# One more order for the expert stage: spreads, weights and hidden turns later, the last unit's mixes together

## The chip, the cores and the metric

One core of a Trainium2 chip runs the whole program. The time is the device time of one execution in microseconds; of the kernel before there are three: 1216.82, 1216.94 and 1217.85 us, median 1216.94. The engines have their own instruction queues and run beside each other: TensorE (PE, and PEld for its weight loads), VectorE (DVE), ScalarE (ACT), GpSimd (POOL) and SyncE (SP), which issues DMAs.

## What is computed

Input x has 2 sequences of 1024 rows of 256 values. First comes grouped-query attention with 16 heads of 128 and 4 key groups, rotary positions and a causal mask, then `x = layernorm(x + attention)`. The second part is a soft mixture of 16 experts with 128 slots each, and it is where the change lies:

```
x_ln = layernorm(x) * gamma + beta          # rows of one sequence
logits = unit(x_ln) * scale @ unit(mu)      # 1024 rows x (16 experts x 128 slots)
dispatch = softmax(logits over the 1024 rows, per slot)
combine  = softmax(logits over the 16 * 128 slots, per row)
h        = gelu((dispatch.T @ x_ln) @ W1 + b1)
out      = combine @ (h @ W2 + b2)
x        = layernorm(x + out)
```

## The kernel before

`plan_experts` writes the order of the whole expert stage out by hand. It returns one list of items, and each engine walks that list in the same order and issues the instructions of the items that are its own. An item therefore stands in every queue behind all items that come before it in the list; what makes it wait is the semaphores of the items it reads from, or whose buffer it takes over.

The loop `for s in range(total + 3)` goes over steps, one expert of one sequence each (s = 0 to 31; 16 and up are the second sequence). Four experts are a unit; `u, j = divmod(s, 4)`. Unit `v = u - 1` is the one whose results are worked off while unit u is made, so unit v's second half is in steps 4v + 4 to 4v + 6, and in the steps after. Units are v = 0 to 7; 7 is the last (`last_unit`) and has no logits beside it. Names of the items, with the engine in brackets:

- logits [TensorE, L1627]: 12 matmuls for one expert, all rows; top [VectorE, L1988 and L1990]: the maximum; exp [ScalarE, L1844]: exponentials of the logits; keep [ScalarE, L1855]: the logits copied, for the combine weights; run [VectorE, L2001]: the running maximum over experts, which needs keep; inverse [VectorE, L2024].
- turn [TensorE, L1637]: transposes of the exponentials in two halves, copied out by turned_a [ScalarE, L1778] and turned_b [VectorE, L2007] into dispatch; wide_inverse [TensorE, L1647]; gather [TensorE, L1676] and gathered [VectorE]; fold [TensorE, L1660] with folded_a [ScalarE, L1770] and folded_b [VectorE, L2016].
- peaks [TensorE, L1715], peak, wide [TensorE, L1724], widened_a and widened_b: the maximum of a unit, as a row; shift [GpSimd, L2181, in the last unit half of it VectorE, L2071]: kept logits minus that maximum; weight [ScalarE, L1883]: their exponential.
- gelu [ScalarE, L1865] with its own table load; hidden_turn [TensorE, L1684]: its transpose, which takes a bank of `turned`; hidden_taken [VectorE, L2055]: the copy out of it.
- mix [TensorE, L1706, and L1702 for the row sums, n = 2]: hidden slots times weights, item `(v, half, n)`; n = 0 and 1 need weights 2n and 2n + 1, n = 2 needs all four. mix_hi [ScalarE, L1890] and mix_lo [VectorE, L2064, L2061] split the result. `thin` puts the three items of one or more mixes.
- spread [TensorE, L1735 and six matmuls of L1738]: 128 rows of the output, item `(v, t)`, t = 0 to 7. t below 4 needs the mixes of half 0, the rest those of half 1. combine [VectorE, L2098 in the first unit of a sequence, else L2102] adds it to what the units before gave. finish and stats_3 [VectorE, L2108, L1926, L1928] end a row tile; vary_3, std, inv_3, normal_a (L1793, ScalarE) and store end the sequence.

Banks of PSUM are shared in turn: `small` (2 banks: gather, fold, mix), `turned` (2 banks: turn, turn_unit, peaks, wide, wide_inverse, hidden_turn), `spread` (2 banks, by t). A fill of `small` or `turned` waits until the fill two before it has been copied out:

```python
n = turned_at[item]
if n >= 2:
    kind, *which = turned_fills[n - 2]
    ...
    if kind == "hidden_turn":
        pe.wait_ge(done["hidden_taken"], which[0] + 1)
```

and a spread waits for the combine two before it:

```python
if count(kind, *which) > 2:
    pe.wait_ge(done["combine"], count(kind, *which) - 2)
```

Of the kernel before, what the change touches and what calls it, by code (L numbers as in the profile page):

```python
# [1088 lines left out]
def plan_experts(sequences, experts, tiles):  # L1089
# [9 lines left out]
    def put(*items):  # L1099
        plan.extend(items)  # L1100
# [4 lines left out]
    def deviations(b):  # L1105
        put(("inv_1", b), ("std", b, "twice"), ("inv_2", b), ("offsets", b))

    def thin(v, half, *parts):
        for n in parts:
            put(("mix", v, half, n), ("mix_hi", v, half, n), ("mix_lo", v, half, n))  # L1110

    def hidden_turned(v):
        put(("hidden_turn", v), ("hidden_taken", v))

    def spread(v, ts):
        if 0 <= v < units:
            for t in ts:
                put(("spread", v, t), ("combine", v, t))
                if v == units - 1 and t < 4:
                    finish(sequences - 1, (t,))  # L1120

    def finish(b, ts):
        for t in ts:
            put(("finish", b, t), ("stats_3", b, t))
# [12 lines left out]
    def fold(u, i):  # L1137
        if u < units and u % 4:
            put(("fold", u, i), (taker(i), u, i))
# [8 lines left out]
    def taker(i):  # L1148

        return "folded_b" if i in (0, 3) else "folded_a"  # L1150
# [42 lines left out]
    for s in range(total + 3):  # L1193
        u, j = divmod(s, 4)
        v = u - 1
        live, ahead = s < total, s + 1 < total
        ripe = 0 <= v < units
        change = s == experts - 1 and sequences > 1
        changed = s == experts and sequences > 1
        last_unit = v == units - 1  # L1200
# [20 lines left out]
            inverse(s // 2)  # L1221
        if ahead and not change:
            put(("top", s + 1))
        if j == 0 and ripe:
            hidden_turned(v)
        if ripe and j == 2 and not last_unit:
            spread(v, (0, 1))
        if j == 3:
            split_mu(s + 3)
        if s == 11 and sequences > 1:  # L1230
# [13 lines left out]
                put(("keep", s + 1))  # L1244
        if s == 6 and sequences > 1:
            put(("vary", 1), ("std", 1, "rows"))
        if ripe and j < 2 and not last_unit:
            put(*[("weight", v, 2 * j + k) for k in range(2)])
        if j in (1, 3) and live:
            put(("gather", s // 2))  # L1250
        if j == 1 and live:
# [26 lines left out]
        if j == 0 and live:  # L1278
            if u == 0:
                fold(1, 0)  # L1280
                fold(1, 1)
            if u == 1:
                fold(2, 0)
        if last_unit and j == 2:
            thin(v, 1, 0)
            spread(v, (0,))
            thin(v, 1, 1)
            spread(v, (1,))
        if s == total + 2 and sequences > 1:
            put(("inv_3", 0, 0))  # L1290
            for half in range(2):
# [9 lines left out]
            turn_units(1, (2, 3))  # L1301
        if ripe and j == 2 and not last_unit:
            thin(v, 1, 1, 2)
            spread(v, (2,))
        if last_unit and j == 2:
            thin(v, 1, 2)
            spread(v, (2, 3))
        if j == 0 and last_unit:
            put(*[("weight", v, k, 0) for k in range(4)])
        if j == 0:  # L1310
            spread(v - 1, (6, 7))
        if j == 0 and last_unit:
            thin(v, 0, 0)
            put(("weight", v, 0, 1), ("weight", v, 1, 1))
            thin(v, 0, 1)
            put(("weight", v, 2, 1), ("weight", v, 3, 1))
            thin(v, 0, 2)
        if s == 6 and sequences > 1:
            deviations(1)
        if s + 4 < total:  # L1320
# [46 lines left out]
def experts(nc, shared, y_sb, raw_mu, mu_loaded, mu_d, w1_d, b1_d, w2_d, b2_d, out_d):  # L1367
# [11 lines left out]
    WIDE = D + 2  # L1379
    assert S == P and KT == 2 and E == 16 and TILES == 8  # L1380
    plan = plan_experts(B, E, TILES)
    kinds, at = {}, {}
    for item in plan:
# [849 lines left out]
```

## Time and profile before

| What | us |
|---|---|
| Median of three runs | 1216.94 |
| The profiled execution | 1216.82 |
| Its span | 1215.0 |
| TensorE busy | 1140.4 (94%) |
| VectorE busy | 805.3 (66%) |
| ScalarE busy | 796.2 (66%) |
| GpSimd busy | 669.4 (55%) |

Busy time is the sum of an engine's instructions. The expert stage begins with the first logits at 813.16 us; what lies ahead of it is attention. In the page's slices TensorE is at 8 or 9 tenths until the last two slices, which show 8 and 4, and its granted clock is 9 tenths or more but in slice 31 (8) and the last two (8 and 7). A timeline row gives the start, the duration, the engine, the line and what it does; a bracket behind it holds the idle time ahead of it and what ended that. The row of a group that overlaps the next one by its pipeline ends a little after the next one's start.

### The profile page before, as it was taken

What the parts mean: (1) busy time and instruction counts of PE and PEld (TensorE: products, weight loads), DVE (VectorE), ACT (ScalarE), POOL (GpSimd) and SP (SyncE); (2) the same over time, 40 slices, a digit from 0 to 9 for tenths busy, and PEclk for the clock granted to TensorE, in tenths of its full rate; (3) what the DMA queues carried; (4) which work ended last, traced back from release to release, by engine and by line L of the source; (5) the groups of instructions that cost most, each with busy time, mean ns of one, the idle gap of its engine ahead of it and who ended that gap; (6) DMA issues with size and microseconds to landing.
All of it is one profiled execution on the core that took longest, in us unless ns stands there. A gap on an engine that the chain in (4) does not pass through costs nothing. (4 is left out here: it accounts for less than half of the span.)

```text
span 1215.0 us, 23724 instructions
## 1 busy us (share of the span) xinstructions
PE 1140.4 (94%) x8050; PEld 1005.7 (83%) x8050; DVE 805.3 (66%) x1904; ACT 796.2 (66%) x1709; POOL 669.4 (55%) x476
## 2 busy tenths in 40 slices
PE   7999999999999999999999999999889888999884
PEld 6899999999989999899899999987577576777653
DVE  6666765676676676666767657766766555776656
ACT  3666766676766677687767766645677855565643
POOL 5866857767657766787766765402445440432310
PEclk9999999999999999999999999999899999999987
DMA  3342111211122111211121112001001010000002
GB/s 109 83 127 58 27 41 34 58 32 45 31 48 55 31 27 49 57 28 31 44 52 37 45 36 49 6 20 44 19 23 36 5 31 19 23 23 23 1 1 69
DMA packets 49458, 47.85 MB, mean 39 GB/s; under 512 B 13325, under 2 KB 43581, under 8 KB 49085
## 3 DMA queue, kind: packets, MB, share of 16 engines
q1 hardware_dynamic: 49052, 46.27, 14.6%
q8 instruction: 67, 1.10, 0.4%
q14 instruction: 51, 0.41, 0.1%
q10 hardware_dynamic: 288, 0.07, 0.0%
HBM read 24.05 MB, written 2.10 MB: 22 GB/s over the span
## 5 line engine op out<-in xcount | busy, mean ns | idle before, releaser
L610 PE MATMUL ring<-kT,qT 128*128 128x512 f32 (+4 forms) x1056 | 237.5, 358 | 4.3 <-DVE kT L936 2.5
L794 ACT ACTIVATE exps<-ring,neg_max 128x128 f32<-128x128 f32 (+7 forms) x256 | 189.2, 742 | 54.6 <-DVE neg_max L947 53.7
L811 ACT ACTIVATE exp_parts<-turned 128x512 fp32r<-128x512 f32 x192 | 114.5, 597 | 125.8 <-PE turned L627 109.9
L610 PEld LDWEIGHTS ring<-kT,qT 128*128 128x128 f32 x1056 | 176.1, 190 | 15.4 <-DVE kT L936 3.0
L650 PE MATMUL mix<-exp_parts,v_parts 128*128 128x256 f32 x1152 | 183.8, 295 | 0.4 <-DVE exp_parts L965 0.4
L627 PE MATMUL turned<-ident,exps 128*128 128x128 f32 x1152 | 178.1, 272 | 2.0 <-DVE exp_parts L965 1.3
L627 PEld LDWEIGHTS turned<-ident,exps 128*128 128x128 f32 x1152 | 141.2, 141 | 19.9 <-ACT exps L794 1.5
L650 PEld LDWEIGHTS mix<-exp_parts,v_parts 128*128 128x128 f32 x1152 | 148.8, 189 | 0.6 <-DVE exp_parts L965 0.6
L965 DVE TENSOR_TENSOR exp_parts<-turned,exp_parts 128x512 fp32r<-128x512 f32 x192 | 131.6, 685 | 25.9 <-ACT exp_parts L811 25.4
L1075 POOL TENSOR_TENSOR cos_part<-taken,cos_sb 128x1024 f32<-128x1024 f32 (+1 forms) x39 | 93.0, 2386 | 90.2 <-ACT taken L756 90.2
L947 DVE CUSTOM_DVE_ANT_1 ring<-ring,hidden 128x640 f32<-128x640 f32 (+3 forms) x128 | 131.3, 1026 | 14.8 <-PE ring L610 13.9
L959 DVE TENSOR_TENSOR diag_parts<-turned,diag_parts 128x256 fp32r<-128x256 f32 x128 | 53.8, 421 | 120.5 <-ACT diag_parts L804 120.5
L574 PE MATMUL ring<-xT,parts 128*128 128x512 f32 x528 | 131.3, 397 | 0.7 <-ACT exps L794 0.6
L1078 POOL TENSOR_TENSOR rotated<-rotated,sin_sb 128x1024 f32<-128x1024 f32 (+1 forms) x39 | 92.3, 2367 | 70.7 <-DMA rotated<-taken 70.7
L574 PEld LDWEIGHTS ring<-xT,parts 128*128 128x128 f32 x528 | 96.0, 188 | 19.9 <-issue 1.2
L662 PE MATMUL ring<-wo_sb,mixed 128*128 128x256 f32 x768 | 106.2, 287 | 1.2 <-DVE mixed L953 1.2
L980 DVE SCALAR_TENSOR_TENSOR y_sb<-ring,inv_sum,y_sb 128x256 f32<-128x256 f32 x256 | 105.7, 474 | 0.5 <-PE ring L662 0.3
L662 PEld LDWEIGHTS ring<-wo_sb,mixed 128*128 128x128 f32 x768 | 96.4, 190 | 2.4 <-DVE mixed L953 1.8
L1082 POOL TENSOR_TENSOR cos_part<-cos_part,rotated 128x1024 f32<-128x1024 f32 (+1 forms) x39 | 92.7, 2378 | 5.9 <-POOL rotated L1078 0.5
L1844 ACT ACTIVATE ffn_exps<-ffn_ring,ffn_neg_max,inv_mu 128x1024 f32<-128x1024 f32 x32 | 38.5, 1203 | 86.5 <-DVE ffn_neg_max L1990 86.5
L953 DVE TENSOR_TENSOR mixed<-mix,mixed 128x256 fp32r<-128x256 f32 x128 | 53.5, 418 | 59.5 <-ACT mixed L818 57.0
L1086 POOL TENSOR_TENSOR qT<-cos_part,qT 128x1024 fp32r<-128x1024 f32 (+1 forms) x32 | 75.8, 2367 | 5.0 <-ACT qT L783 4.3
(261 smaller groups left out, 2279.7 us busy)
## 6 DMA issues: line engine op xcount, KB each, us to landing
rotated<-taken SPq DMA_DIRECT2D x76, 256.0 KB, 3.7
raw_q<-in_L_attn_Wq_dram SPq DMA_DIRECT2D x32, 128.0 KB, 3.6
raw_o<-in_L_attn_Wo_dram SPq DMA_DIRECT2D x32, 128.0 KB, 3.4
ffn_w_sb<-in_L_ffn_W_dram SPq DMA_DIRECT2D x30, 128.0 KB, 2.3
ffn_mu_next<-in_L_ffn_mu_dram SPq DMA_DIRECT2D x28, 128.0 KB, 2.3
y_sb<-in_L_attn_x_dram SPq DMA_DIRECT2D x4, 512.0 KB, 6.0
exps_and_mu<-in_L_ffn_mu_dram SPq DMA_DIRECT2D x1, 2048.0 KB, 8.3
out_dram<-y_sb SPq DMA_DIRECT2D x3, 512.0 KB, 2.9
```

What stands on the lines that cost most here:

```text
L574: last = nc.tensor.matmul(ring_cols(item, half * BANK, BANK), w[:, a, c, :], xT[b][:, m, c, half * BANK:(half + 1) * BANK], start=k == 0, ...
L610: last = nc.tensor.matmul(ring_cols(item, half * BANK, piece), qT[:, H % QUERIES, a, i * P:(i + 1) * P], kT[:, G % 2, m, half * piece:(hal ...
L627: last = nc.tensor.transpose(bank[:, k * P:(k + 1) * P], exp_row(w, i)[:, j * P:(j + 1) * P], ident[:, :])
L650: last = nc.tensor.matmul(mix[:, window % 2, 0:PAIR], v_parts[:, G % 2, a, j * P:(j + 1) * P], parts[:, m, half * PAIR:(half + 1) * PAIR], ...
L662: last = nc.tensor.matmul(ring_cols(item, t * D, D), mixed[:, window % 2, a, t * P:(t + 1) * P], wo_sb[:, H % 2, m, :], start=k == 0, stop ...
L794: nc.scalar.activation(dst, tile, ACT.Exp, bias=neg_max[:, H % 2, i:i + 1], scale=-1.0, accum_out=row_sum[:, H % 2, i:i + 1]).then_inc(don ...
L811: nc.scalar.activation(exp_parts[:, slot % HELD, 0, :], turned[:, n % 2, :], ACT.Copy).then_inc(done[kind], 1)
L947: nc.vector.tensor_tensor_reduce(tile, tile, later, -1.0, 3.0e38, ALU.add, ALU.min, neg_max[:, H % 2, i:i + 1]).then_inc(done[kind], 1)
L965: nc.vector.tensor_tensor(exp_parts[:, slot % HELD, 1, :], turned[:, n % 2, :], exp_parts[:, slot % HELD, 0, :].bitcast(F32), ALU.subtract ...
L980: last = nc.vector.scalar_tensor_tensor(y_row, ring_cols(("output", H, w), t * D, D), inv_sum[:, H % 2, i:i + 1], y_row, ALU.mult, ALU.add)
L1075: nc.gpsimd.tensor_tensor(part, taken[:, cols], cos_sb[:, cols], ALU.mult).then_inc(done[kind], 1)
L1082: nc.gpsimd.tensor_tensor(part, part, rotated[:, cols], ALU.add).then_inc(done[kind], 1)
```

## The change

Four things move in the list. hidden_turn and hidden_taken of a unit go from behind top to behind run and inverse of the same step (and, in the last unit, behind three spreads). Weights 2 and 3 of a unit go from ahead of the gather to behind it and the folds. Spread 0 and 1 go from behind top to behind the mixes (1, 1) and (1, 2) of the same unit. In the last unit the three mixes of half 1 go from between the spreads to behind the mixes of half 0. The items themselves are the same. After the edit all line numbers behind the first hunk are smaller by up to 4, and those of the engines' code by 3.

```diff
--- before.py
+++ after.py
@@ -1221,10 +1221,6 @@
             inverse(s // 2)
         if ahead and not change:
             put(("top", s + 1))
-        if j == 0 and ripe:
-            hidden_turned(v)
-        if ripe and j == 2 and not last_unit:
-            spread(v, (0, 1))
         if j == 3:
             split_mu(s + 3)
         if s == 11 and sequences > 1:
@@ -1244,8 +1240,8 @@
                 put(("keep", s + 1))
         if s == 6 and sequences > 1:
             put(("vary", 1), ("std", 1, "rows"))
-        if ripe and j < 2 and not last_unit:
-            put(*[("weight", v, 2 * j + k) for k in range(2)])
+        if ripe and j == 0 and not last_unit:
+            put(*[("weight", v, k) for k in (0, 1)])
         if j in (1, 3) and live:
             put(("gather", s // 2))
         if j == 1 and live:
@@ -1281,11 +1277,10 @@
                 fold(1, 1)
             if u == 1:
                 fold(2, 0)
+        if ripe and j == 1 and not last_unit:
+            put(("weight", v, 2), ("weight", v, 3))
         if last_unit and j == 2:
-            thin(v, 1, 0)
-            spread(v, (0,))
-            thin(v, 1, 1)
-            spread(v, (1,))
+            spread(v, (0, 1))
         if s == total + 2 and sequences > 1:
             put(("inv_3", 0, 0))
             for half in range(2):
@@ -1301,10 +1296,11 @@
             turn_units(1, (2, 3))
         if ripe and j == 2 and not last_unit:
             thin(v, 1, 1, 2)
-            spread(v, (2,))
+            spread(v, (0, 1, 2))
         if last_unit and j == 2:
-            thin(v, 1, 2)
             spread(v, (2, 3))
+        if j == 0 and ripe:
+            hidden_turned(v)
         if j == 0 and last_unit:
             put(*[("weight", v, k, 0) for k in range(4)])
         if j == 0:
@@ -1315,6 +1311,7 @@
             thin(v, 0, 1)
             put(("weight", v, 2, 1), ("weight", v, 3, 1))
             thin(v, 0, 2)
+            thin(v, 1, 0, 1, 2)
         if s == 6 and sequences > 1:
             deviations(1)
         if s + 4 < total:
```

VectorE in step 22 of unit 4 before, from top of expert 23 on (the copy into `ffn_mixed` is combine, two of them for spread 0 and 1):

```order
L1988 TENSOR_REDUCE ffn_neg_max<-ffn_ring 128x1
L1990 TENSOR_SCALAR ffn_neg_max<-ffn_neg_max,inv_mu 128x1
L2098 COPY ffn_mixed<-ffn_spread 128x258 x2
L2001 TENSOR_TENSOR ffn_run<-ffn_run,exps_and_mu 128x1024
L2024 RECIPROCAL ffn_inv_total<-ffn_total 128x1
L2064 TENSOR_TENSOR ffn_thin_parts<-ffn_small,ffn_thin_parts 128x512
L2061 SCALAR_TENSOR_TENSOR ffn_sums<-ffn_small,ffn_minus,ffn_sums_hi 128x512
L2098 COPY ffn_mixed<-ffn_spread 128x258
```

The same place now, from the same top on:

```order
L1985 TENSOR_REDUCE ffn_neg_max<-ffn_ring 128x1
L1987 TENSOR_SCALAR ffn_neg_max<-ffn_neg_max,inv_mu 128x1
L1998 TENSOR_TENSOR ffn_run<-ffn_run,exps_and_mu 128x1024
L2021 RECIPROCAL ffn_inv_total<-ffn_total 128x1
L2061 TENSOR_TENSOR ffn_thin_parts<-ffn_small,ffn_thin_parts 128x512
L2058 SCALAR_TENSOR_TENSOR ffn_sums<-ffn_small,ffn_minus,ffn_sums_hi 128x512
L2095 COPY ffn_mixed<-ffn_spread 128x258 x3
```

The combines of spread 0 and 1 stand behind run, inverse and the two mix_lo, together with that of spread 2.

VectorE in step 20, from top of expert 21 on, before (the copy into `ffn_hidden_slots` is hidden_taken):

```order
L1988 TENSOR_REDUCE ffn_neg_max<-ffn_ring 128x1
L1990 TENSOR_SCALAR ffn_neg_max<-ffn_neg_max,inv_mu 128x1
L2055 COPY ffn_hidden_slots<-ffn_turned 128x256
L2102 SCALAR_TENSOR_TENSOR ffn_mixed<-ffn_mixed,ffn_fade,ffn_spread 128x258 x3
L2001 TENSOR_TENSOR ffn_run<-ffn_run,exps_and_mu 128x1024
L2024 RECIPROCAL ffn_inv_total<-ffn_total 128x1
L2102 SCALAR_TENSOR_TENSOR ffn_mixed<-ffn_mixed,ffn_fade,ffn_spread 128x258 x2
L2007 COPY ffn_dispatch<-ffn_turned 128x4x128
```

and now:

```order
L1985 TENSOR_REDUCE ffn_neg_max<-ffn_ring 128x1
L1987 TENSOR_SCALAR ffn_neg_max<-ffn_neg_max,inv_mu 128x1
L2099 SCALAR_TENSOR_TENSOR ffn_mixed<-ffn_mixed,ffn_fade,ffn_spread 128x258 x3
L1998 TENSOR_TENSOR ffn_run<-ffn_run,exps_and_mu 128x1024
L2021 RECIPROCAL ffn_inv_total<-ffn_total 128x1
L2052 COPY ffn_hidden_slots<-ffn_turned 128x256
L2099 SCALAR_TENSOR_TENSOR ffn_mixed<-ffn_mixed,ffn_fade,ffn_spread 128x258 x2
L2004 COPY ffn_dispatch<-ffn_turned 128x4x128
```

hidden_taken has gone behind three combines, run and inverse; only two combines stand between it and the copy of turn's second half.

ScalarE at the end of the stage before, from the first mix_hi of the last unit on (`ffn_thin_parts` and `ffn_sums_hi` are mix_hi, `exps_and_mu` the weights, `y_sb` the normalizations of the first sequence):

```order
L1890 ACTIVATE ffn_thin_parts<-ffn_small 128x512
L1883 ACTIVATE exps_and_mu<-exps_and_mu 128x512 x2
L1890 ACTIVATE ffn_thin_parts<-ffn_small 128x512
L1883 ACTIVATE exps_and_mu<-exps_and_mu 128x512 x2
L1890 ACTIVATE ffn_sums_hi<-ffn_small 128x512
L1789 ACT_TABLE_LOAD
L1789 ACTIVATE ffn_std<-ffn_spread_sq 128x8
L1890 ACTIVATE ffn_thin_parts<-ffn_small 128x512 x2
L1793 ACTIVATE y_sb<-y_sb,ffn_offset,ffn_inv 128x256 x8
L1890 ACTIVATE ffn_sums_hi<-ffn_small 128x512
```

and now:

```order
L1887 ACTIVATE ffn_thin_parts<-ffn_small 128x512
L1880 ACTIVATE exps_and_mu<-exps_and_mu 128x512 x2
L1887 ACTIVATE ffn_thin_parts<-ffn_small 128x512
L1880 ACTIVATE exps_and_mu<-exps_and_mu 128x512 x2
L1887 ACTIVATE ffn_sums_hi<-ffn_small 128x512
L1887 ACTIVATE ffn_thin_parts<-ffn_small 128x512 x2
L1887 ACTIVATE ffn_sums_hi<-ffn_small 128x512
L1786 ACT_TABLE_LOAD
L1786 ACTIVATE ffn_std<-ffn_spread_sq 128x8
L1790 ACTIVATE y_sb<-y_sb,ffn_offset,ffn_inv 128x256 x8
```

The last three mix_hi stand ahead of the table load for std and of the eight normalizations.

## Rows read from the trace of the kernel before

**Rows 1.** Stretches: length, busy PE, PEld, DVE, ACT, POOL, then granted clock, DMA share, GB/s.

```profile
1045.00:1091.00 46.00, 43.63 (x329) 34.68 (x328) 32.42 (x59) 28.01 (x46) 19.27 (x12) 1.00 0.06 19
1153.00:1157.00 4.00, 3.46 (x12) 0.53 (x12) 1.16 (x2) 2.04 (x4) 1.26 (x1) 0.50 0.00 0
```

**Rows 2.** TensorE's waits, 813 to 1215: total us, times, longest.

```profile
PE ffn_spread L1735 <- DVE ffn_mixed L2102: 9.2, 3, 6.2
...
PE ffn_turned L1684 <- ACT ffn_hidden_h L1865: 6.0, 3, 2.6
...
PE ffn_turned L1715 <- DVE ffn_dispatch L2007: 3.0, 4, 1.4
PE ffn_turned L1647 <- ACT ffn_dispatch L1778: 2.3, 3, 1.8
```

**Rows 3.** Timeline, TensorE, unit 4: start, duration, what [idle before <-releaser].

```profile
1063.68 3.14 PE L1660 MATMUL ffn_small<-ffn_w_parts,xT 128*128 128x256 f32 x24
...
1068.19 1.08 PE L1706 MATMUL ffn_small<-ffn_kept,ffn_hidden_slots 128*64 128x512 f32 x4 [0.50 <-ACT ffn_kept L1883]
...
1070.20 3.06 PE L1627 MATMUL ffn_ring<-xT,ffn_mu 128*128 128x512 f32 x12
...
1074.83 1.08 PE L1706 MATMUL ffn_small<-ffn_kept,ffn_hidden_slots 128*64 128x512 f32 x4
...
1076.84 0.39 PE L1735 MATMUL ffn_spread<-ffn_b_parts,ffn_sums 128*128 128x258 f32 x1
...
1077.77 1.03 PE L1637 MATMUL ffn_turned<-ident,ffn_exps 128*128 128x128 f32 x8
```

**Rows 4.** Timeline, VectorE, unit 4.

```profile
1052.18 0.41 DVE L2055 COPY ffn_hidden_slots<-ffn_turned 128x256 f32<-128x256 f32 x1
...
1077.27 1.23 DVE L2001 TENSOR_TENSOR ffn_run<-ffn_run,exps_and_mu 128x1024 f32<-128x1024 f32 x1 [1.84 <-ACT exps_and_mu L1855]
...
1079.74 0.41 DVE L2098 COPY ffn_mixed<-ffn_spread 128x258 f32<-128x258 f32 x1
```

**Rows 5.** Timeline, ScalarE, the same stretch.

```profile
1066.10 1.99 ACT L1883 ACTIVATE ffn_kept<-ffn_kept 128x1024 f32<-128x1024 f32 x2
1067.99 0.83 ACT L1770 ACTIVATE ffn_folded<-ffn_small,lengths 128x256 f32<-128x256 f32 x2
```

**Rows 6.** Timeline, TensorE, after waits in units 0, 1 and 3.

```profile
862.95 3.52 PE L1706 MATMUL ffn_small<-ffn_kept,ffn_hidden_slots 128*64 128x512 f32 x8 [1.99 <-ACT ffn_kept L1883]
...
875.97 1.58 PE L1706 MATMUL ffn_small<-ffn_kept,ffn_hidden_slots 128*64 128x512 f32 x4 [1.93 <-ACT ffn_kept L1883]
877.48 1.94 PE L1702 MATMUL ffn_small<-ffn_kept,ffn_ones 128*32 128x512 f32 x8
...
913.48 1.94 PE L1706 MATMUL ffn_small<-exps_and_mu,ffn_hidden_slots 128*64 128x512 f32 x8 [0.19 <-ACT exps_and_mu L1883]
...
1012.13 2.91 PE L1706 MATMUL ffn_small<-exps_and_mu,ffn_hidden_slots 128*64 128x512 f32 x8 [1.99 <-ACT exps_and_mu L1883]
1014.97 3.67 PE L1627 MATMUL ffn_ring<-xT,parts 128*128 128x512 f32 x12
```

**Rows 7.** Timeline, VectorE, the running maximum in units 0 and 1.

```profile
860.99 3.39 DVE L2001 TENSOR_TENSOR ffn_run<-ffn_run,exps_and_mu 128x1024 f32<-128x1024 f32 x1 [1.40 <-ACT exps_and_mu L1855]
...
911.52 2.17 DVE L2001 TENSOR_TENSOR ffn_run<-ffn_run,ffn_kept 128x1024 f32<-128x1024 f32 x1 [0.32 <-ACT ffn_kept L1855]
```

**Rows 8.** Timeline of the end: TensorE, VectorE, ScalarE.

```profile
1175.38 0.44 PE L1684 MATMUL ffn_turned<-ident,ffn_hidden_h 128*128 128x128 f32 x2 [2.26 <-ACT ffn_hidden_h L1865]
...
1186.90 0.19 DVE L2120 RECIPROCAL ffn_inv<-ffn_mixed 128x8 f32<-128x8 f32 x1
...
1197.97 0.75 DVE L2061 SCALAR_TENSOR_TENSOR ffn_sums<-ffn_small,ffn_minus,ffn_sums_hi 128x512 fp32r<-128x512 f32 x1 [4.59 <-ACT ffn_sums_hi L1890]
...
1200.24 0.48 DVE L2102 SCALAR_TENSOR_TENSOR ffn_mixed<-ffn_mixed,ffn_fade,ffn_spread 128x258 f32<-128x258 f32 x1
...
1193.42 4.04 ACT L1793 ACTIVATE y_sb<-y_sb,ffn_offset,ffn_inv 128x256 f32<-128x256 f32 x8 [3.64 <-DVE ffn_offset L2136]
```

## The prediction

> **What bounds the kernel now.** I read the page's slices first: TensorE is busy nearly throughout, and the attention part before 813 us is untouched by the edits. Then the busy time by stretch. In 1045 to 1091, one unit of the expert part, TensorE works 43.6 of 46 us at full clock [rows 1], so it bounds a middle unit: what makes TensorE wait there is paid almost in full, and ScalarE (28.0) and VectorE (32.4) have room on average, but not at every moment. Third, TensorE's waits [rows 2]. The largest single one, 6.2 us, is a spread that waits for a combine, and it lies in the tail; hidden_turn waits 6.0 us in three places for the gelu. Last, the timelines of one whole unit, number 4. Three engines take turns there. After a logits TensorE needs nothing of the others for some 5 us, while top (VectorE), exp and keep (ScalarE), run (VectorE) follow each other. The reader is to see that the row run starts at 1077.27, more than 4 us after the logits' end (1070.20 + 3.06 = 1073.3) [rows 3, 4]: every VectorE item written behind run comes up late.
>
> **The change part by part.** The instructions are the same ones; only places in the four queues move. Own time of the profiled run: 1216.8 us, 1.8 above its span, and equal within 0.2 to the median, so I add the sum to 1216.8.
>
> **Spread 0 and 1 behind the mixes (units 0 to 6).** Before, they are TensorE's work between logits and the last two mixes, and their combines go through VectorE ahead of run. Now TensorE does the two mixes first, then spread 0 and 1, and the combines stand behind run and two mix_lo. Spread 2 writes the buffer of spread 0, so it waits for combine 0. In unit 4: the two mixes (2.0 us, from 1074.83 to 1076.84) now run from 1073.3 to 1075.3, and spread 0 and 1 (1.5 to 1.7 us, the distance from 1073.3 to 1074.83) to 1077.0 [rows 3]. Combine 0 takes the slot that combine 2 has now, 1079.74 to 1080.15 [rows 4]; nothing ahead of it gets earlier, since run waits for keep. Spread 2 starts at 1080.2 and not at 1076.84, so turn starts at 1077.77 + 3.3 = 1081.1. Cost 3.3 us, a wait of about 3.2 us where there was none. What it takes away again: the waits of the run transpose for dispatch (3.0 us in four places) and of the inverse for dispatch (2.3 in three) come right behind the turn [rows 2], and a later TensorE runs into them less. 7 x 3.3 - 5.3 = 17.8 us. Bounds: 0, if the combines came up in time; 23.1, if no wait is absorbed.
>
> **Weights 2 and 3 behind the folds (units 0, 1, 3, 4, 5; in 2 and 6 no fold lies between).** Before, ScalarE does the two exps at 1066.10 for 1.99 and folded_a at 1067.99 for 0.83 [rows 5]. The folds end on TensorE at 1063.68 + 3.14, about 1066.8 [rows 3], so folded_a now starts there, the exps end at 1066.8 + 0.8 + 1.9 = 1069.5, and the mix that starts at 1068.19 [rows 3] starts at 1069.6: 1.4 us. In unit 0 the fold is done before keep ends and only the 0.83 counts. 0.8 + 4 x 1.4 = 6.4 us. What this could hide, an earlier free bank for the second mix, is not what that mix waits for. Bounds 0 and 5 x 1.99 = 10.0.
>
> **hidden_turn late (all units).** Its copy, hidden_taken, now stands on VectorE behind run. The `turned` banks are filled in turn, and the second half of the turn needs the bank of hidden_turn: it cannot start before hidden_taken. Unit 0: run is 860.99 to 864.38 [rows 7]; plus 0.4 for the copy [rows 4] and 0.5 for four of the eight transposes (1.03 [rows 3]), and 0.1 for the reciprocal between, the mix comes at 865.4 and not at 862.95 [rows 6]: 2.5. Unit 1: 911.52 + 2.17 [rows 7] plus the same is 914.7, against 913.48 [rows 6]: 1.2. Units 2 to 6: run takes its ordinary 1.23 [rows 4] and hides beside the two weights; I take 0.25 each. Sum 5.0 (2.5 + 1.2 + 1.3). The 2.6 us that TensorE waits in unit 1 for the gelu go, but they give nothing: exp, keep and two weights follow on ScalarE, and the mix waits for these. Bounds 0 and, with 3.39 for every run, 5.0 + 5 x 2.2 = 16.
>
> **The clock.** After a wait of 1.99 us eight mixes take 2.91 and a logits 3.67 [rows 6], where they take 1.94 [rows 6] and 3.06 [rows 3] otherwise: 1.6 us more. After 1.93 the two mixes take from 875.97 to 877.48 + 1.94 = 879.4 [rows 6], 3.4 for 2.0: 1.4 more. In 1153 to 1157 the granted clock is 0.50, the lower level of 1.2 GHz [rows 1]. The new 3.2 us waits come in six units (in unit 2 TensorE waits about there anyway), less one stretch in unit 0 that was already slow: 5 x 1.6 = 8.0. Unit 1's new wait before the second half of the turn: 1.6. The mix of the weights' edit now waits 0.5 + 1.4 = 1.9 in four units, at the edge of what was followed by a fall: half of 4 x 1.4 = 2.8. Sum 12.4. Bounds 0 and 15.2.
>
> **The tail (unit 7).** Before, ScalarE does eight normalizations, 1193.42 for 4.04, ahead of the last mix_hi, and VectorE has the last mix_lo at 1197.97, so its four-op chains (combine, finish, statistics; 1.6 us each, the distance 1198.7 to 1200.24) stop and go on at 1198.7 [rows 8]. Now the six thin steps go through first. At 1186.9 the first half's last mix_lo ends and the variance starts [rows 8]. Now three more rounds of mix (1.0 [rows 3]), mix_hi and mix_lo come there; each round takes about 1.2 when its engines overlap, so they end at 1190.6. Seven small VectorE operations (variance and inv_3, 0.19 each [rows 8], 1.4 with what lies between) and two chains of 1.6 give 1195.2 for the third chain instead of 1198.7. Gain 3.5; what is late next is VectorE itself. hidden_turn waits 2.26 us [rows 8] in this unit and three spreads now go before it; the third waits for its combine behind four subtractions, so 0.9 remains. Gain 4.4 in all; bounds 0 and 6.2 + 2.3.
>
> **Sum.** 17.8 + 6.4 + 5.0 + 12.4 - 4.4 = +37.2. 1216.8 + 37.2 = 1254.0 us.
>
> **The rivals.**
> (a) The waits come as worked out, but the clock holds: for it, a wait alone need not be followed by a fall. 1254.0 - 12.4 = 1241.6.
> (b) The stalls of the first half are absorbed. ScalarE has the table loads and centring of the second sequence there, and part of what TensorE loses it would have waited anyway. Then units 0 to 2 cost nothing. Their share above: hidden_turn 2.5 + 1.2 + 0.25 = 4.0, weights 0.8 + 1.4 = 2.2, spreads 3 x 3.3 less the 4 or so of the 5.3 that lie there, 5.9, and the clock after unit 1's waits, 1.6 + 1.6 + 0.7 = 3.9. 16.0 less: 1238. Against it: the exp, the gelu and the copies there all start from a TensorE result, so they shift with it.
> (c) Run and the subtraction of the peaks meet on VectorE and GpSimd. Where POOL's shift runs beside it, run takes 3.39 or 2.17 and not 1.23 [rows 7, 4]. If the new order puts run into that stretch in units 3 to 6, hidden_taken and with it the turn are 2.2 later in each: 1254.0 + 8.8 = 1262.8. The Trainium skill has a rule for this (SBUF — State Buffer, "Who interferes with whom"): VectorE with two SBUF inputs and GpSimd take one port pair in turns and the loser stands still for the whole instruction. By that rule the copy hidden_taken itself, which reads PSUM, is safe, and only its place behind run is dangerous. The 3.39 in unit 0 agrees.
> (d) Faster. Everything rests on combine 0 coming up after TensorE needs it. If VectorE came to combine 0 within 1.7 us of the mixes' end, the middle units would lose nothing; the tail gives 4.4 and the gelu waits of the other two places 3.7: 1216.8 - 8.1 = 1208.7. It decides for faster once the middle units together cost under 4.4. Against it: keep, run and two mix_lo stand ahead of combine 0 by name, and they end at 1079.7 [rows 4].
> That the change does nothing can be left out: the queues differ in every unit.
>
> **How the numbers follow.** The forecast 0.50 (its own range 1246 to 1261), (a) 0.19, (b) 0.12, (c) 0.09, (d) 0.10. A difference under 0.2% (2.4 us) can't be told from none here; it would need (d) with the body half paid, 0.01 of its share. The range 1230 to 1267 holds all but (d) and leaves 8 us below (b) and 4 above (c) for the bounds of the single terms. Faster 0.09, same 0.01, slower 0.90.
>
> **What would show it.** Spread: a wait of about 3 us before the b-part matmul of spread 2 in units 0, 1, 3, 4, 5, 6, ended by the combine on VectorE, which then sums to some 20 us in the view of waits in place of 9.2. Weights: the wait of the first mix for ScalarE's exp at 1.9 in place of 0.5. hidden_turn: the turn split in two, its second half waiting for the copy of hidden slots; no wait for the gelu any more. Clock: slices of 0.9 and less in the last third of the row PEclk. Tail: no 6.2 us wait, and the stretch from the last shift to the end some 4 us shorter. The prediction is wrong if combine 0 doesn't end spread 2's wait, or if the logits after it starts at its old distance from the one before.

## The result and the profile after

The changed kernel takes 1255.08 us (median of four runs, 1254.1 to 1255.76) against 1216.88 for the kernel before on the same chip: ratio 1.0312, 95% interval 1.0294 to 1.0331. It is 38.2 us slower; the forecast was 37.2 more. Its profiled execution took 1257.12 us, 2.0 above the median and above the highest of the four, with a span of 1255.3 and a mean granted clock of 0.97. All line numbers are 3 smaller than before's. The page:

```profile
PE 1155.0 (92%) x8050; PEld 1012.0 (81%) x8050; DVE 806.9 (64%) x1904; ACT 798.5 (64%) x1709; POOL 669.3 (53%) x476
...
PEclk9999999999999999999999999998899999999989
```

The same 8050 matmuls keep TensorE busy for 1155.0 us where it was 1140.4 before. No instruction was added, so most of these 14.6 us are matmuls at the lower clock, and the other 25.7 of the profile's 40.3 us (1257.12 - 1216.8) are TensorE standing still. By stretches: the attention ahead of 813 us took 0.9 more, with a granted clock of 1.00 in both, so this much is not the clock; from the peaks of unit 0 to those of unit 7 it is 16.4 more; and the tail took 2.7 less (26.0 before, 23.3 now, at a granted clock of 0.81 and 0.92). TensorE's waits in the expert part, from 813 us on (total us, times, longest):

```profile
PE ffn_spread L1732 <- DVE ffn_mixed L2099: 25.5, 15, 3.3
PE ffn_turned L1634 <- DVE ffn_hidden_slots L2052: 12.1, 7, 4.0
PE ffn_spread L1732 <- DVE ffn_mixed L2095: 9.8, 4, 4.0
PE ffn_small L1703 <- ACT ffn_kept L1880: 8.6, 4, 2.7
...
PE ffn_small L1703 <- ACT exps_and_mu L1880: 6.0, 3, 2.0
...
PE ffn_turned L1712 <- DVE ffn_dispatch L2004: 0.4, 2, 0.2
```

Beside [rows 2]: the spreads wait 35.3 us for combines (L2095 and L2099), where it was 10.4 (the 9.2 of [rows 2] and 1.2 for the copy form, L2098). Of the 35.3, 22.2 stand ahead of spread 2 in the seven middle units, 6.6 ahead of a spread of the next step, where before's had 4.1, and 6.4 in unit 7; a wait of the turn for the copy of the hidden slots is new; the wait for the gelu is gone; and the wait of the peaks' transposes for dispatch has sunk from 3.0 to 0.4, while that of the inverse (2.3) no longer shows. Unit 4, from the mix behind the folds to the turn, TensorE (start, duration, what, idle before and its releaser), beside [rows 3]:

```profile
1095.27 1.73 PE L1703 MATMUL ffn_small<-ffn_kept,ffn_hidden_slots 128*64 128x512 f32 x4 [1.99 <-ACT ffn_kept L1880]
1096.93 1.94 PE L1699 MATMUL ffn_small<-ffn_kept,ffn_ones 128*32 128x512 f32 x8
...
1104.74 0.28 PE L1732 MATMUL ffn_spread<-ffn_b_parts,ffn_sums 128*128 128x258 f32 x1
1104.85 0.87 PE L1735 MATMUL ffn_spread<-ffn_w_parts,ffn_thin_parts 128*128 128x256 f32 x6
1108.92 0.36 PE L1732 MATMUL ffn_spread<-ffn_b_parts,ffn_sums 128*128 128x258 f32 x1 [3.19 <-DVE ffn_mixed L2095]
1109.11 1.40 PE L1735 MATMUL ffn_spread<-ffn_w_parts,ffn_thin_parts 128*128 128x256 f32 x6
1110.31 1.91 PE L1634 MATMUL ffn_turned<-ident,ffn_exps 128*128 128x128 f32 x8
```

and VectorE there, beside [rows 4]:

```profile
1105.89 1.23 DVE L1998 TENSOR_TENSOR ffn_run<-ffn_run,exps_and_mu 128x1024 f32<-128x1024 f32 x1 [2.52 <-ACT exps_and_mu L1852]
...
1107.11 0.67 DVE L2061 TENSOR_TENSOR ffn_thin_parts<-ffn_small,ffn_thin_parts 128x512 fp32r<-128x512 f32 x1
1107.70 0.74 DVE L2058 SCALAR_TENSOR_TENSOR ffn_sums<-ffn_small,ffn_minus,ffn_sums_hi 128x512 fp32r<-128x512 f32 x1
1108.35 0.75 DVE L2095 COPY ffn_mixed<-ffn_spread 128x258 f32<-128x258 f32 x2
```

The reader is to see two things. VectorE idles 2.52 us before run starts at 1105.89, while spread 0 has ended at 1104.9 and spread 1 ends at 1105.7: combine 0 could have run in that gap, but it stands behind run in the queue. And after the 3.19 us wait the eight transposes take 1.91 where they took 1.03 [rows 3]. The clock in these places (length, busy PE, PEld, DVE, ACT, POOL, granted clock, DMA share, GB/s):

```profile
1104.00:1109.00 5.00, 1.81 (x15) 1.63 (x15) 3.11 (x6) 3.62 (x7) 1.79 (x2) 1.00 0.00 0
1109.00:1111.00 2.00, 2.00 (x11) 2.00 (x12) 0.56 (x3) 0.00 (x0) 0.17 (x1) 0.55 0.26 74
```

1.00 before the wait's end and 0.55 just behind it: nearly the whole stretch is at 1.2 GHz.

Where the 40.3 us of the profile arise can be read off by laying the same item of both timelines side by side, unit by unit: how much later it starts after than before, and by how much this lag grows from one item to the next. The forecast's terms are put to the stretch in which they must show.

| stretch | lag grows by, units 0 to 6 | sum | forecast for it |
|---|---|---|---|
| peaks to first mix (hidden_turn) | 3.0, 0.05, 0.4, 1.5, 0.5, 0.7, 0.5 | 6.6 | 5.0 |
| first mix to the mix behind the weights (weights; unit 1's slow mix) | 1.3, 3.2, 0, 1.3, 1.5, 1.5, 0 | 8.8 | 6.4 + 1.6 |
| that mix to the next peaks (spreads, clock) | 3.6, 5.1, 1.0, 4.7, 6.1, 6.5, 2.6 | 29.6 | 17.8 + 8.0 + 2.8 |
| peaks of unit 7 to the end | | -4.7 | -4.4 |

(For example: peaks of unit 7 at 1169.14 before and 1214.18 after, lag 45.0; the end lags 40.3.) The first three rows are together 3.4 us over the forecast (45.0 against 41.6), the whole 3.1 (40.3 against 37.2); the medians differ by 38.2.

### The profile page after: what moved, and what is told of

Read it like the earlier page. It is cut to its first block and busy times, and to the rows that moved or that the text cites. A ratio compares the mean times of both kernels' runs of the same rounds, so it can differ in the third digit from the quotient of the medians.

```text
span 1255.3 us, 23724 instructions
## 1 busy us (share of the span) xinstructions
PE 1155.0 (92%) x8050; PEld 1012.0 (81%) x8050; DVE 806.9 (64%) x1904; ACT 798.5 (64%) x1709; POOL 669.3 (53%) x476
## 5 line engine op out<-in xcount | busy, mean ns | idle before, releaser
L2149 POOL TENSOR_TENSOR parts<-ffn_mu_next,parts 128x256 fp32r<-128x256 f32 x19 | 15.6, 822 | 121.4 <-ACT parts L1749 121.4
```

## The experiments

All are variants of the kernel before unless said, timed in three to five rounds beside it on the same chip. In these batches the kernel before had medians of 1216.7, 1216.7 and 1216.9, with single runs from 1211.3 to 1221.2. Differences in us that stand beside a ratio are that ratio's; the difference of the medians is up to 1.3 us another.

### The four parts, each alone

**Spread 0 and 1 behind the mixes, nothing else.**

```diff
-        if ripe and j == 2 and not last_unit:
-            spread(v, (0, 1))
...
-            spread(v, (2,))
+            spread(v, (0, 1, 2))
```

> Kernel before with the spread edit alone: spread 0 and 1 behind the mixes (1,1) and (1,2). Theory (their combines land behind run on VectorE, so spread 2 waits about 3.2 us in six units, and TensorE's clock falls after it): +17.8 for the waits and +8.0 for the clock, 1242.7 us, ratio 1.021; waits of spread for combine near 28 us in all. Rival (the three edits of the middle units only add up because each makes the other's wait late, alone each is mostly absorbed): under +15, below 1232 us. Rival (clock plays no part): 1234.7.

Measured: 1241.66 us, ratio 1.0207 (1.0182 to 1.0233), 25 us. Its waits:

```profile
PE ffn_spread L1733 <- DVE ffn_mixed L2100: 24.3, 8, 6.3
...
PE ffn_spread L1733 <- DVE ffn_mixed L2096: 8.6, 3, 4.0
```

32.9 us in place of 10.4, of which 6.3 is the tail's old wait, still there; 28 were expected. Two thirds of the whole loss come from this one edit.

**Weights 2 and 3 behind the folds.**

```diff
-        if ripe and j < 2 and not last_unit:
-            put(*[("weight", v, 2 * j + k) for k in range(2)])
+        if ripe and j == 0 and not last_unit:
+            put(*[("weight", v, k) for k in (0, 1)])
...
+        if ripe and j == 1 and not last_unit:
+            put(("weight", v, 2), ("weight", v, 3))
```

> Kernel before with the weights edit alone: weights 2 and 3 behind gather and folds. Theory: the first mix of the next step waits 1.9 us for ScalarE in place of 0.5 in units 1, 3, 4, 5 and 0.8 longer in unit 0: +6.4, and +2.8 if half of these waits are followed by a slow clock: 1226.1 us, ratio 1.0075. Rival (folded_a, now earlier, frees a bank earlier and pays back): no change, 1216.9. Rival (all four waits bring the clock down): 1228.9.

Measured: 1227.76 us, ratio 1.0093 (1.0067 to 1.0119), 11 us. The mix behind the two moved exps in units 0, 1, 3 and 4:

```profile
876.67 1.98 PE L1708 MATMUL ffn_small<-ffn_kept,ffn_hidden_slots 128*64 128x512 f32 x4 [2.66 <-ACT ffn_kept L1885]
...
926.97 1.50 PE L1708 MATMUL ffn_small<-exps_and_mu,ffn_hidden_slots 128*64 128x512 f32 x4 [1.99 <-ACT exps_and_mu L1885]
...
1033.26 1.96 PE L1708 MATMUL ffn_small<-exps_and_mu,ffn_hidden_slots 128*64 128x512 f32 x4 [1.99 <-ACT exps_and_mu L1885]
...
1079.40 1.08 PE L1708 MATMUL ffn_small<-ffn_kept,ffn_hidden_slots 128*64 128x512 f32 x4 [1.99 <-ACT ffn_kept L1885]
```

The wait of 1.99 is the same in units 1, 3 and 4 (and 5). It is followed by slow matmuls in two of the rows shown and by full speed (1.08) in the last. The lag of this mix, read as in the table above, grows by 0.7, 1.5, 0, 1.5, 1.5 and 1.5 us in units 0 to 5: 6.7 where 6.4 were forecast. The rest is mostly clock: TensorE's busy time is 1144.6 us, 4.2 more than before's; behind the mixes of units 0, 1 and 3 the rows show some 3 of it. The interval of the ratio (8 to 14.5 us) holds both the forecast (9.2) and the rival in which all four waits bring the clock down (12.0); it is the rows that tell them apart.

**hidden_turn late.**

```diff
-        if j == 0 and ripe:
-            hidden_turned(v)
...
+        if j == 0 and ripe:
+            hidden_turned(v)
         if j == 0 and last_unit:
```

> Kernel before with hidden_turn and hidden_taken late in all units. Theory: the second half of the turn waits for hidden_taken behind run; +2.5 in unit 0, +1.2 in unit 1, 0.25 in each other, +1.6 clock, -0.9 in unit 7: +5.7, 1222.6 us, ratio 1.0047. Rival (the gelu waits of 6.0 us that go are worth their face value): 1216.9 + 5.0 - 6.0 = 1215.9.

Measured: 1220.46 us, ratio 1.0027 (1.0008 to 1.0045), 3.3 us (1 to 5.5). The waits:

```profile
PE ffn_turned L1637 <- DVE ffn_hidden_slots L2055: 12.5, 7, 4.4
```

Seven waits with 12.5 us for a cost of 3.3: most of them stand in the place of waits that were there before (for keep's weights, for the gelu). In its profiled execution the first mix of units 0 to 6 is 3.0, 1.7, 0.4, 0.4, 0.4, 0.4 and 0.3 us further behind: 6.6, and a slow mix in unit 1 adds 1.35. Then in unit 6, where the kernel before ran at the lower clock [rows 1], the same wait leaves it at full speed:

```profile
1161.73 1.08 PE L1706 MATMUL ffn_small<-ffn_kept,ffn_hidden_slots 128*64 128x512 f32 x4 [1.99 <-ACT ffn_kept L1883]
```

By the next peaks 2.9 of the 8.2 us are given back, and this execution ends 5.3 late: unit 7, where 0.9 was to be gained, gives nothing by the end. So the waits cost some 6 us, and between them and the 3.3 of the ratio stands the clock.

**The tail alone.**

```diff
-            thin(v, 1, 0)
-            spread(v, (0,))
-            thin(v, 1, 1)
-            spread(v, (1,))
+            spread(v, (0, 1))
...
-            thin(v, 1, 2)
             spread(v, (2, 3))
...
             thin(v, 0, 2)
+            thin(v, 1, 0, 1, 2)
```

> Kernel before with the last unit's three mixes of half 1 behind those of half 0, nothing else. Theory: the last mix_hi is no longer behind eight normalizations and the combine chains go on 3.5 us sooner: 1213.4 us, ratio 0.9971, and no 6.2 us wait of a spread. Rival (the end is set by the DMA of the outputs or by the normalizations): 1216.9, no change. Rival (the mixes delay the first combine chain by as much as the last gains): within 1 us.

Measured: 1214.12 us, ratio 0.9982 (0.9967 to 0.9997), a gain of 2.2 us (0.4 to 4.0) where 3.5 were forecast. The longest wait for a combine is 1.5 us; the 6.2 of [rows 2] is gone:

```profile
PE ffn_spread L1732 <- DVE ffn_mixed L2099: 7.1, 8, 1.5
```

Laid beside before's, its profiled execution is 2.7 us late at the peaks of unit 7, behind slow matmuls in units 0 to 3 that this edit doesn't touch, and ends 0.9 early: the tail itself gives 3.6.

**What follows.** By their ratios the four parts are +25.2, +11.3, +3.3 and -2.2: together 37.6 us, where the whole is 38.0 (0.0312 x 1216.9). The parts add up within their error. Their intervals reach 2 to 3 us to either side, about 5 for the sum, so a smaller term that only their meeting makes would not show.

### Is it the place of the combines in VectorE's queue?

TensorE's order as in the spread edit; on VectorE the combines of spread 0 and 1 stand ahead of run:

```diff
-        if ripe and j == 2 and not last_unit:
-            spread(v, (0, 1))
...
+        if ripe and j == 2 and not last_unit:
+            put(("combine", v, 0), ("combine", v, 1))
         if ahead and not change:
             put(("run", s + 1), ("inverse", s + 1))
...
+            put(("spread", v, 0), ("spread", v, 1))
             spread(v, (2,))
```

> As the spread edit alone (spread 0 and 1 behind the two mixes on TensorE), but combine 0 and 1 stand ahead of run on VectorE. TensorE's order is that of the spread edit. Theory (only the combines' place behind run and mix_lo costs): spread 2 finds combine 0 done, the 3.2 us waits go, and what stays is run later by some tenths: 1216.9 to 1219.5 us. Rival (the mixes ahead of the spreads cost by themselves, by the spreads' place on TensorE): as the spread edit alone, about 1242.

Measured: 1220.44 us, ratio 1.0023 (1.0006 to 1.004): of 25 us 2.8 are left (0.7 to 4.9); the median is 0.9 above the range that was expected. TensorE, unit 4:

```profile
1078.57 0.39 PE L1736 MATMUL ffn_spread<-ffn_b_parts,ffn_sums 128*128 128x258 f32 x1
...
1079.51 0.28 PE L1736 MATMUL ffn_spread<-ffn_b_parts,ffn_sums 128*128 128x258 f32 x1
...
1080.33 0.30 PE L1736 MATMUL ffn_spread<-ffn_b_parts,ffn_sums 128*128 128x258 f32 x1
```

The three spreads follow each other with nothing between. And VectorE:

```profile
1079.71 0.43 DVE L2099 COPY ffn_mixed<-ffn_spread 128x258 f32<-128x258 f32 x1 [1.56 <-PE ffn_spread L1739]
1080.54 0.43 DVE L2099 COPY ffn_mixed<-ffn_spread 128x258 f32<-128x258 f32 x1 [0.40 <-PE ffn_spread L1739]
1080.88 1.21 DVE L2002 TENSOR_TENSOR ffn_run<-ffn_run,exps_and_mu 128x1024 f32<-128x1024 f32 x1
```

So the move on TensorE costs little; it is the move on VectorE, which came with it, that costs. Run now has no idle time ahead of it and follows the second combine, which waits for a spread, but in this unit that delays nothing: the lag of this execution behind before's is 3.4 us at the peaks of unit 4 and 3.4 at those of unit 5. It is 0.0 up to the peaks of unit 2, 2.4 at those of unit 3 and stays between 3.4 and 3.7 from unit 4 on, so all of it arises in unit 2 and just behind. There a logits takes 3.92 us, before 3.04, and the turn waits for VectorE's writes into `xT`:

```profile
987.09 1.22 PE L1638 MATMUL ffn_turned<-ident,ffn_exps 128*128 128x128 f32 x8 [1.81 <-DVE xT L1981]
```

Before, this wait is 0.66. No run tells how much of the rest of this unit's lag is the edit and how much the clock.

### How much of it is the clock?

The spread edit, and into the stretch where spread 2 waits, in the six units but unit 2, twelve extra matmuls of 512 columns whose result nobody reads (they go to a bank that the next turn overwrites):

```diff
+            spread(v, (0, 1))
+            if v != 2:
+                put(("filler", s + 1))
+            spread(v, (2,))
```

> The spread edit alone, with 12 matmuls of 512 columns (about 3.0 us) whose result nobody reads between spread 1 and spread 2, in units 0, 1, 3, 4, 5 and 6. They fill the wait for combine 0 with work. Theory (the wait costs its own length and then 1.6 us of slow clock): the own length stays, the clock holds, so 6 to 9 us less than the spread edit alone: about 1235 us. Rival (the granted clock does not depend on the wait): the same as the spread edit alone, about 1242.7, or up to 1 us more.

Measured: 1233.2 us, ratio 1.0129 (1.0112 to 1.0146): by the medians 8.5 us faster than the same kernel without the extra work, by the ratios 9.5; the two ran in different batches, and their intervals leave 3 to 4 us to either side. Unit 4 without it:

```profile
1091.95 0.50 PE L1733 MATMUL ffn_spread<-ffn_b_parts,ffn_sums 128*128 128x258 f32 x1 [3.18 <-DVE ffn_mixed L2096]
1092.24 1.49 PE L1736 MATMUL ffn_spread<-ffn_w_parts,ffn_thin_parts 128*128 128x256 f32 x6
1093.53 1.91 PE L1635 MATMUL ffn_turned<-ident,ffn_exps 128*128 128x128 f32 x8
```

and with it:

```profile
1086.44 2.90 PE L1638 MATMUL ffn_turned<-xT,ffn_mu 128*128 128x512 f32 x12
1089.79 0.36 PE L1744 MATMUL ffn_spread<-ffn_b_parts,ffn_sums 128*128 128x258 f32 x1 [0.44 <-DVE ffn_mixed L2107]
1089.98 0.87 PE L1747 MATMUL ffn_spread<-ffn_w_parts,ffn_thin_parts 128*128 128x256 f32 x6
1090.68 1.04 PE L1646 MATMUL ffn_turned<-ident,ffn_exps 128*128 128x128 f32 x8
```

Spread 2 starts 3.35 us after the filling begins (1089.79 - 1086.44), so the stall is as long as before; but what follows runs at 0.87 and 1.04 instead of 1.49 and 1.91. The stall and the clock are thus two separate prices, about 16.5 and 8.5 us of this edit's 25. TensorE's busy time says the same: the spread edit alone has 1149.6 us, 9.2 more than the kernel before.

### Mending the changed kernel

The changed kernel, with the two combines ahead of run as above and hidden_turn with its copy behind spread 3 to 5 of the unit before, ahead of run:

```diff
         if j == 0 and not changed:
             spread(v - 1, (3, 4, 5))
+        if j == 0 and ripe:
+            hidden_turned(v)
...
-        if j == 0 and ripe:
-            hidden_turned(v)
```

> The changed kernel with two mends on VectorE's order alone: combine 0 and 1 ahead of run, and hidden_taken ahead of run. TensorE and ScalarE keep the order of the change. Theory (what the change costs beside the weights' edit is two copies' places behind run): 1216.7 + 11.1 (weights) + 3.7 (combines early) - 2.3 (hidden turn mended) - 2.6 (tail) = 1226.6 us; 28 of the 38 us are back. Rival (the edits of TensorE's order cost a good part by themselves): 1235 or more.

Measured: 1222.35 us, ratio 1.0045 (1.003 to 1.0061): 33 of the 38 us are back, 4 more than expected. Left is the weights' edit, which costs 11.3 alone, less what the tail and hidden_turn's new place give (2.2 and 3.6, below). Those would leave 5.5, or 8.3 with the 2.8 of the early combines; 5.5 were found. In the profiled execution the weights show as 0.8 us more lag in unit 0 and 1.5 in units 1, 4 and 5, and the tail gives 3.6.

### What of the change is worth keeping

hidden_turn at that place on top of the kernel before, alone and then with the tail's edit:

> Kernel before with hidden_turn behind spreads 3 to 5 but hidden_taken ahead of run. Theory (the cost of the late hidden_turn is its copy's place behind run): no wait of the turn for the copy; the gelu waits (6.0 us) go but the mix waits for the weights on ScalarE anyway: 1215.5 to 1217.5 us. Rival (the gelu wait of TensorE is worth its face value): 1211. Rival (a late hidden_turn costs by its place on TensorE): 1220 or more.

Measured: 1214.34 us, ratio 0.997 (0.9958 to 0.9983), a gain of 3.6 (2.3 by the medians), below the range that was expected and short of the rival's 1211. The gain is clear of noise, but it isn't shown to come from a wait that went: in the profiled execution the lead grows where before's matmuls were slow and these are not (units 0 and 1, and behind the slow mix of unit 6), and the next version has the same order up to unit 7 and gains nothing on the way: its lead is 0.3 us at the peaks of unit 0 and 0.3 at those of unit 7.

> The tail edit and hidden_turn behind spreads 3 to 5, ahead of run, together; no other edit. Theory: -3.5 of the tail, and -0.5 to -1.5 of hidden_turn, of which unit 7 gives the most: 1212.5 us, ratio 0.9964. Rival (the tail edit alone holds all the gain): 1213.4.

Measured: 1212.09 us, ratio 0.9954 (0.994 to 0.9968), a gain of 5.6 where the sum of the two is 5.8. In its profiled execution 3.7 of the 4.0 us come behind the peaks of unit 7.

**And the clock kept up.** The last one, with seven matmuls of 512 columns ahead of each of five mixes that wait 1.9 us or more. They write the bank that the mix then starts afresh, so that they change no result:

```diff
+                    if (v, half, n) in ((0, 0, 0), (0, 0, 1), (2, 0, 1), (3, 0, 0), (6, 0, 1)):
+                        free_small(item)
+                        for i in range(7):
+                            c, a, m = passes[i % 6]
+                            nc.tensor.matmul(small_at_item(item)[:, :], mu[(4 * v + 5 + n) % 3][:, a, c, :], rowsT[:, m, c, 0:BANK],
+                                             start=True, stop=True)
```

> The tail edit and the mended hidden_turn, and seven matmuls of 512 columns whose result is overwritten by the mix that follows, in the bank of that mix, ahead of five mixes that wait 1.94 to 1.99 us for ScalarE (units 0, 2, 3 and 6). Theory (a wait of 2 us brings the clock down and costs 1.4 to 2.8 us beyond itself): the clock holds in these places, 1212.1 - 5 x 1.5 = 1204.6 us, less where the clock did not fall in every execution anyway: 1205 to 1209. Rival (it falls by its own time, whatever TensorE does): 1212 to 1214.

Measured: 1204.8 us, ratio 0.99 (0.9874 to 0.9927): 12.1 us faster than the kernel before and 50 faster than the changed one, the best version found. The first such place, beside the first line of [rows 6]:

```profile
PEclk9999999999999999999999999999999999999998
...
860.02 1.86 PE L1691 MATMUL ffn_small<-xT,ffn_mu 128*128 128x512 f32 x7
862.25 1.94 PE L1709 MATMUL ffn_small<-ffn_kept,ffn_hidden_slots 128*64 128x512 f32 x8 [0.38 <-ACT ffn_kept L1886]
```

Eight mixes take 1.94 us where they took 3.52 [rows 6]; the program has 35 matmuls more. TensorE's busy time is 1138.4 us, 2.0 under that of the kernel before, in spite of them.

## Why the prediction came out as it did

**Spreads: held.** The deciding step, that combine 0 comes up only behind keep, run and two mix_lo, is what the timeline shows: 3.19 us of wait, 3.2 forecast, ended by the combine. With the combines ahead of run 22 of the 25 us went. The sum is less even than it looks: 3.3 us were set down for unit 2 as well, and there the lag grows by 1.0, since TensorE stood waiting in that place before; unit 0 waits 4.0 and not 3.2. And the sign was sized wrong: the spreads wait 35.3 us for combines and not some 20, because the waits ahead of the next step's spreads (6.6) were left out and the tail's 6.2 us came back as shorter waits (6.4 in unit 7). The 5.3 us set off for absorbed waits were right in kind and nearly in size: 3.0 went to 0.4 and 2.3 out of the list, 4.9 together. Rival (d) fell with this.

**Weights: the delay held, its clock was undersized.** ScalarE takes folded_a at the folds' end and the exps behind it, and the mix behind them comes 0.7 us later in unit 0 and 1.5 in units 1, 3, 4 and 5 (the edit alone), where 0.8 and 1.4 were worked out. Alone the edit costs 11.3 us (8 to 14.5), where 9.2 were forecast; TensorE's busy time grew by 4.2 where 2.8 of clock were set down, some 3 of it behind these mixes.

**hidden_turn: right in the first two units, too cheap in the rest, and less in the median.** Unit 0 came as worked out, a little dearer: run 3.37 us long, then the copy, then the turn.

```profile
861.01 3.37 DVE L1998 TENSOR_TENSOR ffn_run<-ffn_run,exps_and_mu 128x1024 f32<-128x1024 f32 x1 [1.73 <-ACT exps_and_mu L1852]
...
864.38 0.40 DVE L2052 COPY ffn_hidden_slots<-ffn_turned 128x256 f32<-128x256 f32 x1
```

In unit 1 the table shows 0.05 where 1.2 were forecast, which looks like a miss and is none. Right behind the peaks the kernel before was at the lower clock for a while and the changed one isn't. Before:

```profile
894.66 3.04 PE L1676 MATMUL ffn_small<-ffn_dispatch,ffn_folded 128*64 128x128 f32 x32
```

and after:

```profile
902.16 1.97 PE L1673 MATMUL ffn_small<-ffn_dispatch,ffn_folded 128*64 128x128 f32 x32
```

The exp of the turn thus lags by 6.85 us (909.04 and 915.89), not by 7.9 as the peaks, and from there to the first mix 1.1 come on. The step that failed is "0.25 each" in units 2 to 6: it was 0.4 to 0.7, and 1.5 in unit 3, of which 0.8 is the end of a slow stretch left by the spreads' wait (the peaks' transposes at 1005.13 take 1.87 us, before 1.06). Alone the edit was forecast at 5.7: its one profiled execution lost 5.3, its ratio says 3.3 (1 to 5.5).

**Rival (b), the first half absorbs it,** found nothing: units 0 to 2 carry 17.6 us of the lag, in all three rows of the table; but of these unit 2 has only 1.4.

**Clock: held in kind, undersized.** Forecast 12.4 for units 0 to 6; there TensorE's busy time grew by 16.4, at most that much of it clock. The 14.6 of the whole program are less only because the tail, where VectorE sets the pace, ran at a higher clock than before. The row PEclk, which was to show the falls, shows little of them: ahead of the last two slices it has an 8 in slices 28 and 29, and before's has one in slice 29 (not 31, as said ahead of the prediction). The part in the spreads, forecast at 8.0, was measured at 8.5 to 9.5 by filling the waits. "Half" of the four mixes behind a 1.99 us wait was just what came: 1.73 and 1.61 for the four matmuls in units 4 and 5, 1.08 in units 1 and 3. Rival (a), the waits without a fall, is ruled out.

**Tail: held for the mixes, luck for hidden_turn.** From the first mix of unit 7 to the end, 33.6 us became 30.0, 3.6 less where 3.5 were forecast. From the peaks to the first mix of that unit 1.1 were gained where 0.9 were forecast for hidden_turn's place, and that was luck: its wait of 2.26 went, but the third spread now waits 2.2 for its combine, and what was gained is that the spreads there run at full speed, with a granted clock of 1.00 (1218.3 to 1225.3), where before's took up to 1.48:

```profile
1177.95 1.48 PE L1738 MATMUL ffn_spread<-ffn_w_parts,ffn_thin_parts 128*128 128x256 f32 x6
```

and after:

```profile
1222.43 0.35 PE L1732 MATMUL ffn_spread<-ffn_b_parts,ffn_sums 128*128 128x258 f32 x1 [2.21 <-DVE ffn_mixed L2099]
1222.62 0.87 PE L1735 MATMUL ffn_spread<-ffn_w_parts,ffn_thin_parts 128*128 128x256 f32 x6
```

The third chain starts at 1238.91, 13.6 us behind the first mix, where it was 17.3 (1198.7 [rows 8] and 1181.43), and VectorE goes on to the next without a pause:

```profile
1238.91 0.48 DVE L2099 SCALAR_TENSOR_TENSOR ffn_mixed<-ffn_mixed,ffn_fade,ffn_spread 128x258 f32<-128x258 f32 x1
...
1240.53 0.48 DVE L2099 SCALAR_TENSOR_TENSOR ffn_mixed<-ffn_mixed,ffn_fade,ffn_spread 128x258 f32<-128x258 f32 x1
```

The 3.6 doesn't depend on the rest of the change: the profiled executions of the tail's edit alone, with hidden_turn early and in the mended kernel gain 3.6, 3.6 and 3.6 us between the first mix of unit 7 and the end. That the runs of the tail's edit alone give 2.2 (0.4 to 4.0) is the clock ahead of unit 7, which differs from run to run by more than this.

**Rival (c)** didn't come: in units 3 to 6 run takes 1.23 us (1105.89 in unit 4) and the wait of the turn for the copy is 0.4 in units 4 to 6. Of the runs that stand ahead of this copy only those of unit 0 (3.37) and unit 1 (1.96) are long, as before [rows 7]. In unit 0 GpSimd's subtraction of the peaks goes on beside it until 863.3, and GpSimd's next instruction takes 1.71 us, from 863.26 to 864.97, where its like takes 0.73. The Trainium skill (SBUF — State Buffer, "Who interferes with whom") says that VectorE and GpSimd share one pair of SBUF ports as an exclusive lock. The trace agrees: the run of two SBUF inputs is stretched from 1.23 to 3.37 and ends 1.1 us after the subtraction, GpSimd's next instruction is stretched beside it, and the copy from PSUM, which has that instruction beside it as well, is not (0.40, against 0.41 before [rows 4]).

The near hit of the sum (37.2 against 38.2) owes something to errors that cancelled: unit 2's spreads and the tail's clock against the clock and the hidden turns of the middle units. Part by part, alone: spreads 25.8 forecast and 25 measured, weights 9.2 and 11.3, hidden_turn 5.7 and 3.3, and the tail's edit 3.5 and 2.2 of gain.

## What to carry to other kernels

When an item is moved on the bottleneck engine by a helper that issues its partner work too, look at where the partner lands in the other engine's in-order queue: here moving two spreads behind two mixes on TensorE cost 2.8 us (0.7 to 4.9), and their combines sliding behind an instruction that waits for ScalarE cost 22 more. Price a new wait by the start of the next unit, not by its length, since part of it replaces waits that were there. And where TensorE must wait, the slow matmuls behind the wait may cost half as much again as the wait itself (here 8.5 us beside 16.5). Compare two traces item by item before trusting a difference of 2 or 3 us in the medians: the tail's 3.6 us showed as 2.2, and hidden_turn's early place showed 3.6 that no wait accounts for.

## What the hardware showed unexpectedly

**The same wait is not always followed by the same clock.** In the kernel before, the third mix of unit 0 waits 1.93 us and takes 1.58 [rows 6]. In the variant with hidden_turn early:

```profile
875.65 1.08 PE L1706 MATMUL ffn_small<-ffn_kept,ffn_hidden_slots 128*64 128x512 f32 x4 [1.93 <-ACT ffn_kept L1883]
```

Full speed after a wait of 1.93 us. With the tail's edit added, which lies 300 us later:

```profile
875.65 1.63 PE L1703 MATMUL ffn_small<-ffn_kept,ffn_hidden_slots 128*64 128x512 f32 x4 [1.94 <-ACT ffn_kept L1880]
```

Nothing ahead of this mix differs between the two, and it starts at the same time, yet the second is at the lower clock: from 875.65 to 877.30 the granted clock is 1.00 in the first and 0.62 in the second. A wait of 3.25 us can leave it too, as in unit 3 of the spread edit alone, where the eight transposes of the turn take 1.03 and not 1.91:

```profile
1045.85 0.36 PE L1733 MATMUL ffn_spread<-ffn_b_parts,ffn_sums 128*128 128x258 f32 x1 [3.25 <-DVE ffn_mixed L2100]
...
1046.76 1.03 PE L1635 MATMUL ffn_turned<-ident,ffn_exps 128*128 128x128 f32 x8
```

This would fit that the kernel before ranges over 10 us (1211.3 to 1221.2) from run to run; its runs differ in mean granted clock, 0.985 in one of 1213.2 us and 0.979 in one of 1217.7. What decides it in one execution was not found out.

**Matmuls whose result nobody reads can pay.** 72 of them, in six waits, brought 8.5 us; 35 of them, in five waits of the best version, 7.3 us by the medians and 6.6 by the ratios. In both the wait was there anyway and the extra work ended within it: the mixes that followed still waited 0.37 to 0.39 us. Extra work that outlasts its wait was not tried.
